# Message groups of 512 edges, with part of the last stage's work taken into the message stage

## The edit

The message stage now takes 49 groups of 512 edges (four chunks), with its row operations, statistics and selection on tiles twice as wide, and with one turning product per chunk that covers all columns of its selection matrix instead of one per pair of chunks. Within each group up to two quarters of one of the first 22 blocks of the last stage ("early" blocks, `NX`) are taken through relu, the turning back, the addition of x and the first norm. Of these 22 blocks 16 are stored to DRAM (in the space of the first table) and six stay in SBUF. The last stage begins with the six, and spreads the 16 among the other 76, which are taken in full as before. The closing statistics of u move from the end of the stage before to the start of the message stage, and the loops of both stages are unrolled in the program. New functions for the early blocks run on each engine, in a fixed place in the loop over groups. The core of the diff:

```diff
...
+NX = 22
+KM = 4
+MRING = 4
+MSEL = 3
...
+        KEPT = min(NX, EBUF)
+        NSTORED = NX - KEPT
+        order, early_next, full_next = [(NSTORED + i, None) for i in range(KEPT)], 0, NX
+        rest_of = NE + 1 - KEPT
+        for i in range(rest_of):
+            if (i * NSTORED + rest_of // 2) % rest_of >= rest_of - NSTORED:
+                order.append((early_next, None))
+                early_next += 1
+            else:
+                order.append((full_next, full_next - NX))
+                full_next += 1
+        assert early_next == NSTORED and order[-1] == (NE, NE - NX)
+        x1v = row_blocks(agg, sh, EG)
...
+                def load_early(e):
+                    after(sp, f_ut, (e - EBUF + 1) * 4)
+                    load_u(sp, e, e)
+                    if e >= EBUF:
+                        sp.wait_ge(x1_stored[e % EBUF], loaded(e - EBUF))
+                    load_x(sp, e, e, xve)
...
+                def add(g):
+                    pool.wait_ge(m_sums, g + 1)
+                    pool.wait_ge(m_target, g + 1)
+                    after(pool, m_added, g * (16 * KM))
+                    pool.sem_inc(pool_passed, 1)
+                    for k in range(KM):
+                        c = g * KM + k
+                        pool.indirect_dma_start(agg2, IOA(ap=tsrc[:, c:c + 1], axis=0), sums[g % 2][:, k, :], None,
+                                                compute_op=ALU.add).then_inc(m_added, 16)
...
+                def select(g, k):
+                    c = g * KM + k
+                    if k == 0:
+                        dve.wait_ge(m_row, g + 1)
+                        after(dve, m_pt, (g - MSEL + 1) * KD)
+                    chosen = select_chunk(k, ksrc[:, c:c + 1], keyrow[g % 2], sel[g % MSEL][k], scnt[:, c:c + 1])
+                    if k == KM - 1:
+                        chosen.then_inc(m_sel, 1)
...
+                def rows(g):
+                    slot, turn = g % MRING, g // MRING + 1
+                    dve.wait_ge(mu_gathered[slot], turn * (16 * KM))
+                    nc.vector.tensor_tensor(ru[slot][:, :, :], ru[slot][:, :, :], sc, ALU.mult).then_inc(m_a, 1)
+                    if g:
+                        choose(g)
+                    dve.wait_ge(m_a, g + 1)
+                    nc.vector.tensor_tensor(ru[slot][:, :, :], ru[slot][:, :, :], bi, ALU.add).then_inc(m_b, 1)
+                    if g:
+                        aim(g)
+                    dve.wait_ge(m_b, g + 1)
+                    dve.wait_ge(mx_loaded[slot], turn * 16)
+                    nc.vector.scalar_tensor_tensor(out=rx[slot][:, :, :], in0=ru[slot][:, :, :], scalar=0.0, in1=rx[slot][:, :, :],
+                                                   op0=ALU.max, op1=ALU.add).then_inc(m_y, 1)
+                    dve.wait_ge(m_y, g + 1)
+                    for q in range(KM // 2):
+                        last = nc.vector.bn_stats(stat[:, g % 2, q, :], rx[slot][:, 2 * q:2 * q + 2, :].rearrange("p k d -> p d k"))
+                    last.then_inc(m_s, 1)
...
+                def early_y(h):
+                    e, q = h // 4, h % 4
+                    if not 0 <= e < NX:
+                        return
+                    dve.wait_ge(f_wr, h + 1)
+                    if q == 0:
+                        dve.wait_ge(xn_loaded[e % EBUF], loaded(e))
+                    y = xn[e % EBUF][:, 2 * q:2 * q + 2, :].rearrange("p g d -> p (g d)")
+                    nc.vector.tensor_tensor(y, fwr[:, :], y, ALU.add).then_inc(f_y, 1)
+                def early_stats(h):
+                    e, q = h // 4, h % 4
+                    if not 0 <= e < NX:
+                        return
+                    dve.wait_ge(f_y, h + 1)
+                    last = nc.vector.bn_stats(fest[:, e % 2, q, :],
+                                              xn[e % EBUF][:, 2 * q:2 * q + 2, :].rearrange("p g d -> p d g"))
+                    if q == 3:
+                        last.then_inc(f_s, 1)
...
+                for g in range(NM + 3):
+                    small = scales(g) if g < NM else []
+                    late = early_inverse((g - 3) // 2) if g >= 3 and g % 2 and (g - 3) // 2 < NX else []
+                    if g < NM:
+                        rows(g)
+                    early_y(2 * g - 1)
+                    if small:
+                        small.pop(0)()
+                    early_stats(2 * g - 1)
+                    if small:
+                        small.pop(0)()
+                    for k in range(KM):
+                        if g + 1 < NM:
+                            select(g + 1, k)
                         if small:
                             small.pop(0)()
-                    dve.wait_ge(mu_gathered[slot], (use + 1) * (16 * K))
-                    nc.vector.tensor_tensor(ru[slot][:, :, :], ru[slot][:, :, :], sc, ALU.mult).then_inc(m_a, 1)
...
+                    if late:
+                        late.pop(0)()
+                    early_y(2 * g)
+                    if late:
+                        late.pop(0)()
+                    early_stats(2 * g)
+                    for step in late:
+                        step()
...
+                    for k in reversed(range(KM)):
+                        last = nc.scalar.activation(rx[g % MRING][:, k, :], rx[g % MRING][:, k, :], ACT.Identity,
+                                                    bias=mrs[:, g % 2, 2, k:k + 1], scale=mrs[:, g % 2, 0, k:k + 1])
...
+                def early_store(e):
+                    if not 0 <= e < NSTORED:
+                        return
+                    act.wait_ge(f_x1, e + 1)
+                    act.dma_start(block_of(x1v, e, 128), xn[e % EBUF][:, :, :].rearrange("p g d -> p (g d)")).then_inc(x1_stored[e % EBUF], 16)
...
+                act.wait_ge(s2, 16)
+                for g in range(NM + 5):
+                    if 0 <= g - 1 < NM:
+                        turn(g - 1)
+                    if g < NM:
+                        deviation(g)
+                    early_relu(2 * g)
+                    if 0 <= g - 1 < NM:
+                        evacuate(g - 1)
+                    spread(g + 2)
+                    if g < NM:
+                        message(g)
+                    if g % 2 == 0:
+                        early_store((g - 6) // 2)
+                    early_relu(2 * g + 1)
+                    if g % 2 == 0:
+                        early_deviation((g - 2) // 2)
+                        early_scaled((g - 4) // 2, 0)
+                    else:
+                        early_scaled((g - 5) // 2, 1)
...
+                        after(pe, m_turned, (g - 1) * KD + h + 1)
+                        for j in reversed(range(KM)):
+                            last = nc.tensor.matmul(pturn[:, h * 512:h * 512 + (j + 1) * 128], rx[g % MRING][:, j, h * 128:(h + 1) * 128],
+                                                    sel[g % MSEL][j][:, :], start=(j == KM - 1), stop=(j == 0),
+                                                    skip_group_check=True)
...
+                def early_back(h):
+                    if not 0 <= h < 4 * NX:
+                        return
+                    pe.wait_ge(f_wt, h + 1)
+                    after(pe, f_y, h)
+                    for r in range(2):
+                        for j in range(KD):
+                            last = nc.tensor.transpose(fwr[:, r * D + j * 128:r * D + (j + 1) * 128],
+                                                       fwt[h % 2][:, j, r * 128:(r + 1) * 128], ident[:, :])
+                    last.then_inc(f_wr, 1)
+                spread(0)
+                for g in range(NM + 1):
+                    early_turn(2 * g)
+                    if 0 <= g - 1 < NM:
+                        combine(g - 1)
+                    early_back(2 * g - 1)
+                    spread(g + 1)
+                    if g < NM:
+                        turn(g)
+                    early_turn(2 * g + 1)
+                    early_back(2 * g)
...
+                for i in range(EBUF, NE + 1):
+                    b, f = order[i]
+                    if f is not None and f >= EBUF:
+                        sp.wait_ge(e_ut, (f - EBUF + 1) * 2)
+                        load_u(sp, b, NX + f)
+                    sp.wait_ge(e_v, (i - EBUF + 1) * 2)
+                    load_x(sp, b, held(i), xve if f is not None else x1v)
...
```

More of the change, by code:

```diff
@@ L721, in _ @@
                 second(NB, NB % 2, TP)
[L723 to L732, removed]
             @block.scalar
@@ L902, in gnn @@
[L902 to L914, removed]
+        st2 = sb("st2", [128, 4, D], f32, ph)
+        rx = [sb(f"rx{s}", [128, KM, D], f32, ph) for s in range(MRING)]
+        ru = [sb(f"ru{s}", [128, KM, D], f32, ph) for s in range(MRING)]
+        sel = [[sb(f"msel{s}_{k}", [128, (k + 1) * 128], f32, ph) for k in range(KM)] for s in range(MSEL)]
@@ new lines, in gnn @@
+        diag = [sb(f"mdiag{s}", [128, KM, 128], f32, ph) for s in range(2)]
```

(287 more changed lines are left out.)

377 lines of the change are left out of this document (177 added, 200 removed).

## The program it belongs to

```python
agg = segment_sum(x[src], dst, N)
z = (1.0 + eps_gin) * x + agg
t = relu(batchnorm(z @ W1 + b1, g1, bt1))            # batchnorm: over all N rows
u = t @ W2 + b2 + x
x1 = layernorm(x + relu(batchnorm(u, g2, bt2)))      # layernorm: over the 256 of a row
support = x1 @ W.T
out = layernorm(x1 + segment_sum(edge_weight[:, None] * support[dst], src, N))
```

## Baseline

| | |
|---|---|
| time, median of 3 runs | 5390.59 us (5389.84 to 5393.84) |
| the profiled execution | 5394.05 us, its span 5392.4 us |
| message stage: first row operation to first table load of the last stage | 3603.09 to 4323.04 us, 720 us |
| last stage: from there to the end | 1069 us |
| VectorE statistics of 128x512 / of 128x256 | 0.697 / 0.424 us |
| VectorE selection of 128 / 256 columns | 0.345 / 0.480 us |
| VectorE addition 128x512 | 0.69 us |
| ScalarE scaling of 128x256 in the first norm | 0.515 us |

### Profiler output for the unedited kernel

One profiled execution on the slowest core, in us unless ns is written; L12 is line 12 of the kernel. 1 busy time (PEld: TensorE's weight loads), 2 busy tenths in 40 slices (PEclk: granted clock), 3 DMA queues, 4 the chain that ended last, 5 costly groups with the idle time before them and its releaser, 6 DMA issues. The chain is left out here.

```text
span 5392.4 us, 86631 instructions
## 1 busy us (share of the span) xinstructions
PE 4017.2 (74%) x26830; PEld 2983.3 (55%) x26830; DVE 3813.5 (71%) x6389; ACT 3023.6 (56%) x5247; POOL 2561.7 (48%) x1586
## 2 busy tenths in 40 slices
PE   8133327887999999999999999976776555555553
PEld 6122224444677777777777777755665454555553
DVE  4111108998677777777777777766665489999998
ACT  1000003443566666666666666644443389999999
POOL 7167770000566666666666666658877600000000
PEclk9666669999999999999999999988778767677776
DMA  9955559997455555555555555545566579999997
GB/s 397 426 131 86 85 75 368 410 410 303 172 210 210 210 208 208 208 208 208 208 209 209 209 208 208 207 172 114 116 127 153 114 307 395 396 394 395 396 394 270
DMA packets 342604, 1312.22 MB, mean 243 GB/s; under 512 B 46066, under 2 KB 98034, under 8 KB 267194
## 3 DMA queue, kind: packets, MB, share of 16 engines
q1 hardware_dynamic: 198358, 873.99, 42.6%
q0 software_dynamic: 98752, 230.92, 18.1%
q10 hardware_dynamic: 45428, 206.53, 9.4%
HBM read 821.77 MB, written 489.49 MB: 243 GB/s over the span
## 5 line engine op out<-in xcount | busy, mean ns | idle before, releaser
L792 DVE TENSOR_TENSOR tl<-tf,th 128x512 f16<-128x512 f32 (+1 forms) x784 | 1054.9, 1401 | 266.7 <-ACT th L745 266.7
L863 POOL TENSOR_TENSOR usum<-usum,ub 128x1024 f32<-128x1024 f32 x196 | 643.9, 3285 | 667.8 <-DVE ub L805 667.7
L705 PE MATMUL pc<-w2h,th 128*128 128x256 f16 x3136 | 855.4, 273 | 1.4 <-DVE ub L805 1.4
L707 PE MATMUL pc<-w2h,tl 128*128 128x256 f16 x3136 | 855.4, 273 | 0.0
L706 PE MATMUL pc<-w2l,th 128*128 128x256 f16 x3136 | 855.3, 273 | 0.0
L757 ACT ACTIVATE sq<-ub 128x1024 f32<-128x1024 f32 x196 | 207.2, 1057 | 779.0 <-DVE ub L805 779.0
L1265 PE MATMUL wr<-ident,wt 128*128 128x128 f32 x1568 | 317.6, 369 | 437.8 <-ACT wt L1289 437.8
L742 ACT ACTIVATE tf<-pt,bias,scale 128x512 f32<-128x512 f32 (+1 forms) x784 | 612.1, 781 | 9.5 <-PE pt L695 9.5
L745 ACT ACTIVATE th<-pt,bias,scale 128x512 f16<-128x512 f32 (+1 forms) x784 | 616.1, 786 | 0.0
L396 PE MATMUL comb<-rows_x,sel 128*128 128x256 f32 x980 | 269.9, 440 | 456.1 <-DMA rows_x<-in_x,gsrc 300.3
L866 POOL TENSOR_TENSOR qsum<-qsum,sq 128x1024 f32<-128x1024 f32 x196 | 548.9, 2800 | 0.0
(11 more groups left out here) (181 smaller groups left out, 9732.8 us busy)
## 6 DMA issues: line engine op xcount, KB each, us to landing
agg<-zrows SPq DMA_DIRECT2D x198, 1024.0 KB, 9.7
xb<-in_x SPq DMA_DIRECT2D x195, 512.0 KB, 9.5
ab<-agg SPq DMA_DIRECT2D x195, 512.0 KB, 8.8
xc<-in_x SPq DMA_DIRECT2D x195, 512.0 KB, 4.6
ac<-agg SPq DMA_DIRECT2D x195, 512.0 KB, 5.6
ubuf<-ub ACTq DMA_DIRECT2D x195, 512.0 KB, 4.7
un<-ubuf SPq DMA_DIRECT2D x97, 1024.0 KB, 9.1
xn<-in_x SPq DMA_DIRECT2D x97, 1024.0 KB, 7.3
```

Source lines behind the costliest of these rows:

```text
L705: nc.tensor.matmul(o, th[s][:, k, c], w2h[:, k, :], start=(k == 0), stop=False)
L707: last = nc.tensor.matmul(o, tl[s][:, k, c], w2h[:, k, :], start=False, stop=(k == KH - 1))
L792: nc.vector.tensor_tensor(tl[s][:, m, 0:n], tf[:, m, 0:n], th[s][:, m, 0:n], ALU.subtract).then_inc(tl_ready, 1)
L863: nc.gpsimd.tensor_tensor(usum[0:P], usum[0:P], ub[s][0:P], ALU.add).then_inc(usum_done, 1)
```

## Measured

Run time went up by 5.9%.

The changed kernel takes 5711.31 us (5710.53 to 5711.78 in four runs) against 5392.22 us before: a ratio of 1.0592, interval 1.0573 to 1.061. It is slower by 319 us. The two traces split this by stage. The message stage is counted from its first row operation to the first table load of the last stage.

A forecast was written before the change was run, and what follows sets the result against it. A circle of waits through VectorE, TensorE and ScalarE was to bound message-stage groups at about 22 us. The kernel before, 5391 us, plus 370 there, minus 58 in the last stage, gave about 5,700 us, range 5,570 to 5,810.

The forecast's parts named there:

- The time of a group: Message stage: a period of about 22 us per group of 512 edges with early work.
- an idle stretch of 11.5 us: VectorE, each message-stage group: idle through message activations 2.2, turning product 7, early transposes 1.6 and handovers 0.7 us.
- 7 us for a product of 2,560 columns: TensorE's turning product in each group: 7 us taken from 5.0 to 9.7, as the clock starts low after idleness.
- 10.5 us of VectorE's own work: VectorE, each message-stage group: row operations, statistics or early additions, selections and small operations, about 10.5 us.
- two transposes and the handovers: Part of VectorE's idle time per group: two early transposes on TensorE 1.6 us, handovers 0.7 us.
- the first 44 groups: Message stage: 44 groups with early work at a period of about 22 us take 968 us.
- the rest of the stage: Message stage: five groups without early work take 90 us, head and tail 35 us.
- The circle: Message stage: VectorE's early quarter waits behind TensorE's turning product, which waits for ScalarE's message; period about 22 us.
- GpSimd's floor: Message stage: the change keeps GpSimd's 392 issues, so 13.5 us per 512 edges stays a floor.
- The 14.7 us: Message stage before the change: GpSimd's gathers and adds pace the groups, at 14.7 us per 512 edges.
- The gain of the last stage: DMA-bound last stage: transfers of 1.05 MB fall from 380 to 358, 22 x 2.65 us = 58 us saved.
- The other side: Early halves slip into VectorE's idle time, groups stay at 14.7 us, kernel 5,333 us; faster was given 0.09.

## Afterwards

### Why the prediction held, and which of its steps missed

**The main cause is the order of the work on TensorE, VectorE and ScalarE, not its amount.** The message stage grew from 720 to 1090 us, because in every group VectorE waited for an early quarter that TensorE turned back only after the group's turning product, which in turn waited for that group's message from ScalarE, whose scales VectorE had made last. With the same instructions, and only TensorE's and ScalarE's order altered so that the key spreading and one early quarter stand ahead of the combining product, the other early quarter ahead of the turning product, and the message ahead of the evacuation, the message stage took 723 us and the kernel 5342.9 us, ratio 0.9889 to the kernel before, instead of 5711.3 us. The clock granted to TensorE rose with both orders altered, from 0.80 to 0.91. With TensorE's order altered alone it stayed at 0.80, and a group still fell from 22.6 to 17.1 us; how much the clock gave of the further 3 us, to 14.15, is not shown. The Trainium skill, page "PSUM — Partial Sum Buffer", section "Engine vs sequencer instructions", says that the queues of VectorE and ScalarE are strict FIFO and that matmuls complete in program order. The trace agrees: 10.26 us of idleness a group ahead of VectorE's addition, released by the transposes that stood behind the product.

**The time of a group was predicted nearly as measured, in part by luck.** The prediction put together an idle stretch of 11.5 us, with 7 us for a product of 2,560 columns, and 10.5 us of VectorE's own work, a period of about 22 us. In a group of the trace the product took 7.14 us and VectorE's work 10.1 us, but that idle stretch was 10.26 us, as two transposes and the handovers took some 1.1 us less than thought. A second wait of 2.27 us, which was not in the sum, made it 22.6 us in all. The stage came out at 1090 us, as forecast, by cancelling as well: the first 44 groups took 987 us where 968 were forecast, and the rest of the stage 103 us where 125 were.

**The idle time was put in one place, and lies in two.** The forecast had all of it behind the turning product. Of 12.53 us a group, 10.26 lie there; 2.27 lie ahead of the next selection, where the other early quarter waits behind the combining product. That product waits for ScalarE's copy of the turned product, which stands behind early work on ScalarE, so from the turning product on the longest path ran mostly over ScalarE and the combining product, and not, as forecast, over VectorE's row operations. In four groups near the start, where the second wait was nil, the period was 19.8 to 20.6 us. The circle also does not need the early work, which the prediction made its link. With no early blocks and the order of the change the groups still took 16.8 us and the kernel 5539.8 us: the key spreading for the next selection stands behind the combining product on TensorE, and the deviation, the first step of the message's scales, behind the copy of the turned product on ScalarE. With the order altered and no early blocks they took 13.8 us and the kernel 5392.9 us, as before the change.

**GpSimd's floor was right.** The prediction kept 13.5 us per 512 edges as what the gathers and adds allow. It bound nothing in the changed kernel, where GpSimd was busy 46% of the time, and it is near what the altered order came down to (13.8 us without early blocks, 14.15 with them). The 14.7 us that the prediction read as the pace before is the stage's 720 us shared out over its groups, head and tail included; the row operations came every 6.90 us, 13.8 per 512 edges, so GpSimd's gathers and adds filled nearly all of it.

**The gain of the last stage was right in kind, and too small by 6 us.** The forecast counted 22 transfers of 1.05 MB at the 395 GB/s of the stage's middle, 58 us. Measured: 64 us. Over the whole stage, its ends with it, the rate was 371 GB/s before (1069 us) and 373 after (1005 us): 22 x 1.0486 / 0.372 = 62 us. The rate was the term that was mis-sized; the last 2 us stay open.

**A step was missing.** The closing statistics of u (the sums for the batchnorm's scale) moved behind the end of the stage before; VectorE's idle time ahead of them went from 10.03 to 25.48 us, and the message stage began 11 us later. Nothing in the sum stood for that. This term and the 6 us are small against the 370, and of opposite sign, so the forecast of 5,700 us met 5711 closely partly by their cancelling.

**The other side was real, but needs another order.** The strongest way to a faster kernel was that the early halves slip into VectorE's idle time and the groups stay at GpSimd's pace: 5,333 us. The kernel with both orders altered came near that, with groups of 14.15 us and 5342.9 us in all. The page "Perfetto Trace Analysis" of the Trainium skill, section "Optimization Strategy", says that interleaving stretches of a kernel with different limits may improve it. Both outcomes are measured here: with the altered order the early work lowers the ratio from 1.0 to 0.9889, with the order as given it raises it from 1.0266 to 1.0592.

### What to carry to other kernels

When work is moved into another loop, write down for one turn of the loop, engine by engine, what stands ahead of what, and follow each wait round until it comes back to the engine where it began: the longest such path bounds the period, however idle the engines are. Here the period was 22.6 us where the busiest engine, TensorE, had some 14.9 us of work a group (131.55 of 200 us). Work that does not depend on this turn's long product belongs ahead of it in the queue, and a message that others wait for belongs ahead of an evacuation that nobody waits for yet; here the second of these paid only once the first was done (5706 us for the second alone, 5461 for the first alone, 5343 for both, against 5711 for neither).

### What the runs showed of the hardware that was not expected

- TensorE's granted clock did not follow its busy share. With TensorE's order altered alone it was busy 159 of 200 us at a granted clock of 0.80, the same as in the changed kernel at 132 of 200 us. With ScalarE's order altered as well it was busy 163 of 200 us at 0.91. In the run with TensorE's order altered alone a turning product took 7.59 us after 3.41 us of idleness; with both orders altered one took 4.55 us after 3.21 us:

```profile
4003.62 4.55 PE L1307 MATMUL pturn<-msel,rx 128*128 128x512 f32 x16 [3.21 <-issue]
```

  After nearly the same idleness the granted clock over the product was 1.00 in the latter, the upper of the clock's two levels (1.2 and 2.4 GHz), and 0.60 in the former, mostly the lower. What decided it was not tried. So the prediction's reason for its 7 us, that the clock starts low after an idle stretch, fits the changed kernel (a granted clock of 0.63 over its 7.14 us product, after 5.05 us of idleness) and not the product shown with both orders altered.
- The added transfers did not slow GpSimd's adds. With both orders altered they took 1.78 us each with early blocks (220 GB/s from 3900 to 4100 us) and 1.86 us without (151 GB/s).
